# A six-stage transformer kernel: layer-norm bias added inside the tile loop, prefix sums by scans, and a reordered attention start

## What was changed

(a) The bias (`lnb` or `ffn_bias`), times 0.5, is added to x in eight pieces of four columns inside the first body of the tile loop, from a copy that PE broadcasts into PSUM; the one add over all of x behind the loop goes. (b) The running counts are made by one scan instead of copies and shifted adds, slot ends of the experts by integer rounding and a second scan, and both slot choices in one multiply and one reduce. (c) The loads of the first four heads are put among the stores of q and k; V is projected partly among the first row maxima and evacuated by ACT, without bias; `bv` is folded into `bo` by a product with Wo in the first stage. (d) `lnw`, `lnb` and `ffn_bias` are loaded at the start, and the moments take one instruction fewer.

```diff
+FIRST_LOADS = (7, 9, 11, 13)
+V_EARLY = 2
+V_AT = {-2: (5, 8, 11, 14), -1: (3, 6)}
...
         def v_bank(s, j):
-            return (6, 7, 2, 3)[j % 4] if s.kind == "attn0" else 4 + j % 4
+            return (7, 2, 0, 1)[j % 4]
...  # SP, attention
+                if m in FIRST_LOADS:
+                    load(FIRST_LOADS.index(m), FIRST_LOADS.index(m))
...
-            for r in range(RING):
-                load(r, r)
-            sp.wait_ge(s.v_evac, NB)
+            sp.wait_ge(s.v_evac, N // BLK)
...  # ACT, attention
+            for j in range(NB):
+                b, k0 = j // 2, (j % 2) * TPB
+                act.wait_ge(s.v_done, j + 1)
+                nc.scalar.copy(vall[...], ps[:, v_bank(s, j), :]...).then_inc(s.v_evac, 1)
...  # PE, ffn
+            for u in range(2):
+                mm = nc.tensor.matmul(ps[:, 6 + u, 2 * P:3 * P], ident, (lnb, ffn_bias)[L][:], start=True, stop=True)
+            mm.then_inc(s.bias_ready, 1)
+            if s.k == 0:
+                pe.wait_ge(c_ready, 3)
+                nc.tensor.matmul(ps[:, 7, 3 * P:4 * P], osb[:, 0, 0:P], wo[0][:], start=True,
+                                 stop=True).then_inc(rw_mean, 1)
+                pe.wait_ge(c_ready, 4)
...  # PE, attention
-            for j in range(NB):
+            for j in range(V_EARLY):
+                project_v(j)
...
-            pe.wait_ge(s.v_evac, NB)
             pe.wait_ge(s.qkv_free, 2 * NB)
...
             for n in (-2, -1):
-                for part in s.pieces.spread(n):
+                for k, part in enumerate(s.pieces.spread(n)):
                     ring(0, n, part)
+                    if k in V_AT[n]:
+                        project_v(j)
+                        j += 1
+            pe.wait_ge(s.v_evac, NB)
...  # DVE, route
-                link(v.memset(a[:, 0:1, :], 0.0))
-                link(v.tensor_copy(a[:, 1:NT, :], tot[:, 0:NT - 1, :]))
-                k = 1
-                while k < NT:
-                    link(v.tensor_copy(b[:, 0:k, :], a[:, 0:k, :]))
-                    link(v.tensor_tensor(b[:, k:NT, :], a[:, k:NT, :], a[:, 0:NT - k, :], ALU.add))
-                    a, b = b, a
-                    k *= 2
+                link(v.tensor_tensor_scan(upto, carry[:].rearrange("p e t -> p (e t)"), ps[:, 7, 0:NT * E], 0.0,
+                                          ALU.mult, ALU.add))
...
-                    (total, fit, n_tiles, and three rounds of copy and shifted add: 13 instructions)
+                    link(v.tensor_scalar(padded_i[:], upto[:, NT - 1, :], float(TS - 1), None, ALU.add))
+                    link(v.tensor_scalar(padded_i[:], padded_i[:], 4 * T - TS, None, ALU.bitwise_and))
+                    link(v.tensor_copy(padded[:], padded_i[:]))
+                    link(v.tensor_tensor_scan(ends[:], carry[:, 0, 1:1 + E], padded[:], 0.0, ALU.mult, ALU.add))
+                    link(v.tensor_tensor(base[:], ends[:], padded[:], ALU.subtract))
...
-                for k, sel in enumerate((sel1, sel2)):
-                    link(v.tensor_tensor(a[:], sel[:], lg[:], ALU.mult))
-                    link(v.tensor_reduce(slot_f[:, k, :], a[:], AX.X, ALU.add))
+                (one multiply and one reduce over both)
...  # DVE, ffn
+                dve.wait_ge(s.xn_act, NB * (s.k + 1))
+                dve.wait_ge(s.bias_ready, s.ffns + 1)
+                if s.k == 0:
+                    dve.wait_ge(par_in, 16 * N_SMALL)
+                    (bv into columns of osb, product added to bo)
...
+                        if first:
+                            own = slice(q * TPB, (q + 1) * TPB)
+                            v.scalar_tensor_tensor(x[:, own, :], bcast(ps[:, 6 + q % 2, 2 * P:3 * P], 1, TPB), 0.5,
+                                                   x[:, own, :], ALU.mult, ALU.add)
...
-                r = (s.tiles - 2) % Y_RING
-                dve.wait_ge(y_out[r], 32 * (s.y0[r] + len(range(r, s.tiles - 1, Y_RING))))
-                link(v.scalar_tensor_tensor(x[:], bcast((lnb if s.L == 0 else ffn_bias)[:], 1, NT), 0.5, x[:],
-                                            ALU.mult, ALU.add))
...  # DVE, attention
-                (eight evacuations of V, with bv in attn0, between the projections and the first maximum)
...  # loads: lnw, lnb, ffn_bias from SP's twelve small ones to ACT's first ones
-N_FIRST, N_SMALL = 4, 12
+N_FIRST, N_SMALL = 7, 9
```

More of the change, by code:

```diff
@@ L152, in __init__ @@
             self.lg_done = shared["lg_done"]
+            self.bias_ready = shared["bias_ready"]
             self.ex_in = shared["ex_in"]
@@ L300, in build @@
         work_bf = work[:].bitcast(BF16)
-        lg, r1, r2, sel1, sel2 = (sb(n, [P, NT, E]) for n in ("lg", "r1", "r2", "sel1", "sel2"))
+        lg = sb("lg", [P, NT, E])
+        rr, sels = sb("rr", [P, 2, NT, E]), sb("sels", [P, 2, NT, E])
+        r1, r2, sel1, sel2 = rr[:, 0], rr[:, 1], sels[:, 0], sels[:, 1]
+        carry = sb("carry", [P, E, NT])
         top1, top2, pw1, pw2 = (sb(n, [P, NT]) for n in ("top1", "top2", "pw1", "pw2"))
-        sel_bf = sb("sel_bf", [P, NT, E], BF16)
+        sel_bf = sb("sel_bf", [P, E, NT], BF16)
         room, slot_f = sb("room", [P, 2, NT]), sb("slot_f", [P, 2, NT])
@@ L319, in build @@
         token_of, row_of = sb("token_of", [P, HALVES], I32), sb("row_of", [P, HALVES], I32)
-        total, n_tiles, ends, ends2, base = (sb(n, [P, E]) for n in ("total", "n_tiles", "ends", "ends2", "base"))
-        fit = sb("fit", [P, E, T // TS])
+        padded, ends, base = (sb(n, [P, E]) for n in ("padded", "ends", "base"))
+        padded_i = sb("padded_i", [P, E], I32)
         tile_cmp = sb("tile_cmp", [1, TILES[0], E])
@@ L340, in build @@
         bqk = sb("bqk", [P, 4])
-        bv, bo, wo = sb("bv", [P, D]), sb("bo", [P, D]), [sb(f"wo_{k}", [P, D]) for k in range(2)]
+        bv, bo, wo = sb("bv", [P, 1]), sb("bo", [P, D]), [sb(f"wo_{k}", [P, D]) for k in range(2)]
         wd = sb("wd", [P, 2, 32])
@@ L378, in build @@
         stage_done = sem("stage_done")
-        shared = {n: sem(n) for n in ("x_stats", "xn_act", "x_new", "tr_done", "tr_evac", "lg_done", "ex_in",
+        shared = {n: sem(n) for n in ("x_stats", "xn_act", "x_new", "bias_ready", "tr_done", "tr_evac", "lg_done", "ex_in",
                                       "ex_ready", "sel_ready", "cnt_done", "map_ready", "hot_ready", "tab_done",
@@ L407, in sp_attention, with load @@
         def sp_attention(sp, s):
+            def load(n, slot):
+                q_src = qp[bass.ds(n, 1), :, :].rearrange("o p t -> (o p) t")
+                sp.dma_start(qs[0:KQ, slot, :], bcast(q_src, 0, PARTS)).then_inc(s.qk_in[slot], 16)
+                for a in range(PARTS):
+                    k_src = kp[bass.ds(n, 1), a * DH:(a + 1) * DH, :].rearrange("o p t -> (o p) t")
+                    sp.dma_start(ks[a * PARTS * DH:(a + 1) * PARTS * DH, slot, :],
+                                 bcast(k_src, 0, PARTS)).then_inc(s.qk_in[slot], 16)
             for m in range(2 * NB):
@@ L494, in sp_ffn @@
             if s.k == 0:
-                small = [(lnw[:], ins["lnw"].partition_broadcast(P)),
-                         (lnb[:], ins["lnb"].partition_broadcast(P)),
-                         (ffn_bias[:], ins["ffn_bias"].partition_broadcast(P)),
+                small = [(bv[:], ins["bv"]), (bo[:], ins["bo"].partition_broadcast(P)),
                          (trig[:], ins["trig"]), (wqkv[:], ins["wqkv"]), (bqk[:], ins["bqk"]),
-                         (bv[:], ins["bv"].partition_broadcast(P)), (bo[:], ins["bo"].partition_broadcast(P)),
                          (wo[0][:], ins["wo0"]), (wo[1][:], ins["wo1"]), (wd[:], ins["wd"]), (wu[:], ins["wu"])]
@@ L568, in exponentials @@
                 else:
-                    nc.scalar.activation(r1[:], r1[:], ACT.Exp).then_inc(s.ex_ready, 1)
+                    nc.scalar.activation(r1, r1, ACT.Exp).then_inc(s.ex_ready, 1)
             if not zero:
@@ L661, in act_attention @@
                     act_turned(act, s, HB + j, 6 + j % 2)
+            for j in range(NB):
+                b, k0 = j // 2, (j % 2) * TPB
+                act.wait_ge(s.v_done, j + 1)
+                nc.scalar.copy(vall[:, b * H:(b + 1) * H, k0:k0 + TPB, 0:DH].rearrange("p h k d -> p k h d"),
+                               ps[:, v_bank(s, j), :].rearrange("p (k h d) -> p k h d", k=TPB, h=H)).then_inc(s.v_evac, 1)
             def evacuate(n, slot):
@@ L696, in _ @@
             first = [(consts[:], ins["consts"]), (rw[0][:], ins["rw0"]), (rw[1][:], ins["rw1"]),
-                     (rb[:], ins["rb"].partition_broadcast(P))]
+                     (rb[:], ins["rb"].partition_broadcast(P)), (lnw[:], ins["lnw"].partition_broadcast(P)),
+                     (lnb[:], ins["lnb"].partition_broadcast(P)),
+                     (ffn_bias[:], ins["ffn_bias"].partition_broadcast(P))]
             for dst, src in first:
@@ L742, in pe_ffn @@
             pe.wait_ge(s.sel_ready, s.ffns + 1)
-            sel = sel_bf[:].rearrange("p t e -> p (t e)")
```

(110 more changed lines are left out.)

## The computation

```python
x = x + 0.5 * _L0_ffn_ref(_layernorm(x))   # top-2 experts + residual, then layernorm with ln_w, ln_b
x = x + _L0_attn_ref(_layernorm(x))        # q, k with bias and rope; v = xWv + bv; inter @ Wo + bo
x = x + 0.5 * _L0_ffn_ref(_layernorm(x))
x = x + 0.5 * _L1_ffn_ref(_layernorm(x))   # capacity 1024 per expert, places by running count, + bias
x = x + _L1_attn_ref(_layernorm(x))        # causal, q, k, v through a width-32 compression
x = x + 0.5 * _L1_ffn_ref(_layernorm(x))
```

## Where the time went without the edit

| what | value |
|---|---|
| median of three runs | 2514.0 us |
| profiled execution, its own time | 2513.58 us |
| its span | 2511.7 us |
| PE, DVE, ACT, POOL busy | 81%, 61%, 55%, 30% of the span |
| granted TensorE clock, mean | 0.91 |
| first ffn0: POOL's first gather issue, last scatter issue | 52.96, 251.61 us |
| POOL waiting to issue a scatter (L1039), all stages | 83.1 us on "issue", 3.8 us on DVE |
| first ffn0: L1255 starts | 35.87 us |
| first attn0: issue of the first head's four loads starts; they land | 371.59; 378.2 us |
| first attn0: PE starts the first head's main pass | 397.66 us |
| first ffn0: weights, then twelve small parameter loads issued by SP | 51.79 to about 66 us |
| attn1: DVE's last split ends; its first row maximum starts | 1711.3; 1722.68 us |

### Profiler output for the unedited kernel

How to read it: one execution, slowest core, us unless ns; L and a number is a source line. 1 busy time by engine, 2 the same in 40 slices (tenths; PEclk the granted TensorE clock), 3 DMA queues, 4 the chain that set the end, 5 groups by cost and what they waited for, 6 DMA issues and landing times.

```text
span 2511.7 us, 78132 instructions
## 1 busy us (share of the span) xinstructions
PE 2044.2 (81%) x32728; PEld 1425.1 (57%) x32728; DVE 1530.9 (61%) x2743; ACT 1370.6 (55%) x2874; POOL 751.4 (30%) x887
## 2 busy tenths in 40 slices
PE   3987079999999999994976168658999999994973
PEld 2876043555555555553865167515777777773863
DVE  7000888888888888865001930177777777767004
ACT  4433255777777777774432422153666666674320
POOL 1777231111000000002776157711010110100774
PEclk7999588999999999997998579976999999997996
DMA  3655231011010101103555222232111111101224
GB/s 121 196 164 155 69 104 36 31 33 33 31 34 30 35 30 35 31 11 99 185 164 144 74 60 77 65 115 83 45 46 43 47 44 44 46 31 54 76 78 128
DMA packets 109388, 183.98 MB, mean 73 GB/s; under 512 B 38496, under 2 KB 59904, under 8 KB 107904
## 3 DMA queue, kind: packets, MB, share of 16 engines
q1 hardware_dynamic: 90304, 141.45, 17.8%
q0 software_dynamic: 18176, 37.26, 5.4%
q10 hardware_dynamic: 576, 0.51, 0.1%
HBM read 132.21 MB, written 41.68 MB: 69 GB/s over the span
## 4 chain that ended last, share of the span: by engine, by line
PE 62%; DVE 12%; POOL 12%; issue 7%; DMA 4%; ACT 2%; SPq 1%; POOLq 0%; DVEq 0%; ACTq 0%
PE ps L887 34%; PE ps L965 15%; POOL results L1039 7%; PE ps L781 5%; POOL work L1030 5%; PE ps L793 4%; DMA results<-work,row_of 2%; PE ps L908 1%; DVE rowmax L1450 1%; DVE sums L1158 1%; DVE x L1362 1%; DVE xn L1376 1%; DMA work<-results 1%; ACT xn L542 1%; DVE xn L1371 1%
## 5 line engine op out<-in xcount | busy, mean ns | idle before, releaser
L679 ACT ACTIVATE work<-ps 128x512 f32<-128x512 f32 (+3 forms) x1792 | 909.3, 553 | 365.9 <-PE ps L887 354.4
L1450 DVE TENSOR_REDUCE rowmax<-ps 128x1 f32<-128x1024 f32 (+7 forms) x1024 | 978.6, 987 | 185.2 <-PE ps L887 173.2
L887 PE MATMUL ps<-qs,ks 128*32 128x512 bf16 (+3 forms) x7168 | 642.9, 357 | 0.1
L887 PE MATMUL ps<-ks,qs 96*32 96x512 bf16 (+3 forms) x7168 | 603.1, 365 | 10.4 <-DVE rowmax L1450 5.5
L965 PE MATMUL ps<-work,vr 128*32 128x256 f32 (+1 forms) x7424 | 601.9, 351 | 1.6 <-ACT osb L667 1.4
L1086 POOL TENSOR_TENSOR mp<-mf,nil 8x128 bf16<-8x128 f32 x128 | 57.1, 446 | 1144.0 <-DVE mf L1458 1144.0
L1030 POOL DMA_INDIRECT work<-tokens_in,token_of x284 | 274.5, 966 | 305.6 <-DVE token_of L1301 220.3
L781 PE MATMUL ps<-work,wts 128*128 128x256 f32 x1136 | 290.9, 401 | 60.6 <-issue 42.3
L887 PEld LDWEIGHTS ps<-qs,ks 128*32 128x32 bf16 x7168 | 257.9, 96 | 121.4 <-ACT work L679 4.9
L1039 POOL DMA_INDIRECT results<-work,row_of x284 | 295.8, 1042 | 87.0 <-issue 83.1
L887 PE MATMUL ps<-cbf 128*32 128x128 bf16 x4096 | 321.2, 221 | 0.0
(11 more groups left out here) (182 smaller groups left out, 1577.9 us busy)
## 6 DMA issues: line engine op xcount, KB each, us to landing
wts<-in_experts SPq DMA_DIRECT2D x78, 578.0 KB, 4.0
qs<-q_parts SPq DMA_DIRECT2D x128, 144.0 KB
ks<-k_parts SPq DMA_DIRECT2D x384, 48.0 KB
work<-results SPq DMA_DIRECT2D x64, 256.0 KB, 6.0
tokens_in<-xn SPq DMA_DIRECT2D x8, 1024.0 KB, 3.8
wts<-in_experts SPq DMA_DIRECT2D x16, 512.0 KB
q_parts<-parts SPq DMA_DIRECT2D x48, 128.0 KB, 2.3
k_parts<-parts SPq DMA_DIRECT2D x48, 128.0 KB, 2.3
```

The lines of the kernel that those rows point to most:

```text
L679: nc.scalar.activation(ws[:, kt, hf * BLK + lo:(hf + 1) * BLK], ps[:, g % 3, lo:BLK], ACT.Exp, scale=s.scale).then_inc(s.exp_done, 1)
L887: mm = nc.tensor.matmul(ps[own, bank, c0:c1], weights[:, own], moving, start=start, stop=stop, skip_group_check=True)
L1450: return v.tensor_reduce(rowmax[:, (r + 2) % RING, q:q + 1], wide, AX.X, ALU.max)
```

## Measured

The edit saved 1.3% of the run time.

The changed kernel takes 2482.44 us (median of four runs, 2482.06 to 2482.63), beside 2515.22 us for the kernel before on the same chip: ratio 0.9871, 95% interval [0.9858, 0.9883], 32.8 us less. The profiled execution has a span of 2480.6 us, 31.1 us less than before; the mean granted clock is 0.92, the busy shares are PE 82%, DVE 61%, ACT 56%, POOL 30%.

What follows compares the result with a forecast made beforehand. The prediction took POOL's back-to-back gathers and scatters to bound the ffn stages. Gains of 12 (bias), 17.5 (routing), 1 (moments) and 8 (attention), less 1.5 (start), gave 37 us: 2477 us, between 2463 and 2493.

Steps and rivals of the forecast that it cites:

- the bias add's operand: End of each ffn stage: without the add reading both operands from SBUF, POOL's last scatter lands 3 us earlier, 12 us in four.
- POOL bounds the ffn stages: ffn tile loops: POOL issues gathers and scatters back to back, about 199 us in ffn0, so routing time saved returns in full.
- The term itself: Routing ahead of the ffn loops: scan for running counts, fewer small instructions and joined slot choices save 17.5 us together.
- One scan: Routing's running counts: one scan, estimated at 0.7 us, replaces 3.7 us of work, saving 3 us each, 12 us in four.
- POOL's lead: First ffn stage: PE waits for the parameter loads, but POOL's lead of eight tiles should hide it.
- the forecast's way to a slower kernel: Bias pieces block POOL, V projections and delayed stores outweigh the attention gap, parameter loads hold the first tile; about 2524 us, slower 0.02.
- Attention: Attention starts: early loads remove gaps of 9.5 and 11.4 us; after V projections and delayed stores, 5 and 3 us are kept.
- DVE's gap ahead of the first maximum: attn0 start: DVE ends splitting at 369.4 us and starts maxima at 378.9, held by the loads; early loads remove 9.5 us.
- Three more loads ahead of the first constants: Kernel start: three more broadcast loads stand before the first constants are released, losing 1.5 us.
- the shorter moments: The moments computation, made shorter, adds perhaps 1 us of gain.

## Afterwards

### Why the prediction was right, and where its terms were off

The forecast was 2477 us within 2463 to 2493, and the kernel took 2482.4 us: direction and range held, and so did the mechanism of the largest gain. One step failed. The sum of 37 us was made of terms that were off on both sides, so that it came near the measured 32.8 is in part luck. Differences between runs below are good to a few us.

**The main cause of the gain** is the bias add's operand. The forecast said that POOL's last scatter is held back while DVE runs one add with both operands in SBUF, and that reading the bias from PSUM frees it. Right: with the single add put back behind the loop the kernel took 2499.6 us, and with that same add reading its bias from PSUM 2482.1 us, 17.6 us less, over half of the whole gain of 32.8. With the bias read from PSUM, one add behind the loop was as fast as the eight pieces inside it (2482.1 and 2482.4 us): cutting the add up and moving it gained nothing that was measured. The size was put at 12 us, 3 us a stage. The issue alone fell from 5.0 to 0.97 us, and issue to landing from 6.29 to 2.23 us: 4 us a stage, 16 in four, near the 17.6 that came back. The Trainium skill, on the page "SBUF — State Buffer", section "Who interferes with whom", says that a DVE instruction with two SBUF inputs contends with a GpSimd instruction that reads SBUF, and that one with at most one SBUF input, outside certain modes, does not. The two runs agree: 4.97 us beside the first kind, 0.97 us beside the second, for a scatter that takes its row numbers from SBUF (the tile `row_of`).

**POOL bounds the ffn stages**, so routing time comes back in full. Right for the later stages: from first gather to last scatter they took 198.9 to 199.5 us (ffn0) and 162.5 to 162.9 us (ffn1) in every trace, whatever moved ahead of them. The term itself was too large, 17.5 us against the 12.1 us that went when the old routing was put back (13.8 us by the stretches ahead of the four first gathers). One scan was well priced (0.7 us, measured 0.69), though the forecast gave no row for it. But it left out that the selection must now be written in another order, 1.27 instead of 0.42 us, and that the add behind the scan reads across that order, 0.59 instead of 0.42 us. These two cost 1.0 us in each of four stages.

**The step that failed** is that POOL's lead, the eight tiles that it may gather ahead of PE, would hide PE's wait for the parameter loads in the first stage. It was priced at nothing and cost 4 to 6 us. The nine loads are issued just behind 2.3 MB of weights, and the DMA engines were busy 82% of the time from 49 to 58 us and 76% from 58 to 67 us. The last load landed at 66.4 us, 8.8 us after its issue began. PE started its first tile 17.9 us after POOL's first gather instead of 8.1, and POOL, out of buffers and then short of a first result to scatter, stood idle 6.4 us beyond its usual gaps. The chance was seen in the forecast's way to a slower kernel, but no landing time was worked out for the load that would come last. With the wait, the product of `bv` and Wo that needs the loads, and its addition to `bo` moved behind the loop, the kernel took 2476.5 us, and POOL's loop in the first ffn0 199.1 us; it took 205.5 us in the changed kernel and 203.4 to 205.5 us in the six traces that keep the wait.

**Attention.** The forecast kept 5 us in attn0 and 3 us in attn1, 8 in all, from loading the first heads early. With the old attention start put back (late loads, all of V projected first and evacuated by DVE) the kernel was slower by 8.3 us, so the sum was right, but by luck, since the split was not: attn0 gave 7.5 to 8.6 us and attn1 nothing clear of the noise. The forecast also read DVE's gap ahead of the first maximum as held by the loads alone. Timeline of the kernel before:

```profile
369.30 2.47 DVE L1443 TENSOR_TENSOR vall<-ps,bv 128x512 f32<-128x512 f32 x4
...
376.69 0.69 DVE L1443 TENSOR_TENSOR vall<-ps,bv 128x512 f32<-128x512 f32 x1 [0.43 <-PE ps L878]
...
378.25 1.05 PE L887 MATMUL ps<-ks,qs 96*32 96x512 bf16 x16 [1.60 <-DMA ks<-k_parts]
```

DVE evacuates V until 377.4 us, and only the last 1.5 us are a wait that goes back to the loads. So the gap went because both left, the late loads and V's evacuation by DVE; early loads alone would have left most of it.

In attn1 the first maximum did start 7.9 us earlier after the first split of q, and the ramp from there to the first exponential then took 9.2 us more. The windows view of the kernel before and of the kernel after, over that ramp in attn1 and, for the kernel after, in attn0 too (its first line; us, then busy time of PE, PEld, DVE, ACT and POOL with counts, granted clock, DMA share, GB/s):

```profile
1722.00:1737.00 15.00, 12.15 (x169) 3.88 (x165) 11.85 (x17) 0.00 (x0) 0.86 (x2) 0.50 0.19 65
```

```profile
367.00:389.00 22.00, 16.92 (x161) 9.36 (x165) 17.94 (x17) 6.69 (x10) 1.03 (x3) 0.81 0.34 102
1688.00:1712.00 24.00, 21.59 (x193) 14.23 (x197) 12.32 (x18) 7.18 (x12) 0.86 (x2) 0.50 0.32 97
```

PE is busy 21.6 of 24 us in attn1 after the change, at a granted clock of 0.50, which is 1.2 GHz; in attn0 it was granted 0.81, between the two levels. One V projection in attn1 takes 2.07 us, as the timeline after shows:

```profile
1696.54 2.07 PE L898 MATMUL ps<-wu,xn 32*128 32x128 f32 x8
1696.67 0.56 DVE L1455 TENSOR_REDUCE rowmax<-ps 128x1 f32<-128x384 f32 x1 [1.66 <-PE ps L910]
```

A causal maximum over 384 columns keeps DVE 0.56 us, after DVE has waited 1.66 us for PE: the six projections fall where PE, not DVE, sets the pace. Leaving them out shortened the ramp by 5.4 us in attn1 and by 2.4 us in attn0. The other 3.8 us in attn1 did not come back. With the projections gone, SP's queue was next: it was still issuing delayed stores and loads of V when the first head's maxima were ready, and PE waited 3.58 us for them.

**Start.** Three more loads ahead of the first constants were priced at 1.5 us; DVE's first use of the constants moved from 9.06 to 10.45 us, 1.4 us; in the six other traces with these loads it lay between 10.11 and 11.19 us.

The terms as measured: 17.6 (bias operand) + 12.1 (routing) + 8.3 (attention) - 5.9 (parameter wait) - 1.4 (start) = 30.7 us of 32.8. The rest, about 2 us, was not tested alone and is within the error of such a sum; the shorter moments, forecast at 1 us, lie in it.

### What to carry to other kernels

When a GpSimd-issued DMA is on the path, look at where the operands of the DVE instruction beside it lie: one of them in PSUM cost nothing here, both in SBUF cost 4.0 us beside an instruction of 4.4 us. Before an engine that feeds a bounded ring is made to wait for a load, work out when the last load of that group lands, how long the ring's lead lasts, and when the first result must be there. Work moved into a ramp is free only if that engine has idle time there at the clock it is granted then; here the same move gained 7.5 to 8.6 us in the stage with full-width maxima and nothing clear in the one with shorter, causal ones.

### What the runs showed of the hardware

Beside a DVE add with both operands in SBUF, the scatter's issue, 0.97 us by itself, lasted until 0.84 and 0.85 us after the add had ended, in the kernel before and in the run with that add put back. It looks held until the add was done, and not slowed in proportion. A scan over 256 columns with its data in PSUM took 0.69 us, where an add of the same size took 0.42; a scan over 8 columns took 0.17 us, like any small instruction. Writing 256 bf16 values per partition in transposed order took 1.27 us instead of 0.42. None of the 32 bias pieces of 0.69 us slowed POOL's issues beside them: the longest scatter issue in the changed kernel is 1.00 us.
